# A sequence moves from paged to dense experts, and a routing beside the first expert groups

## The chip, the cores and the metric

The kernel runs on one core of one Trainium2 chip. Its time is measured on the device in microseconds (us), from the start to the end of one launch; the median of three runs before the change is 1736.71 us (1735.65 to 1741.25). One more execution was taken with the hardware profiler, and all rows below come from it.

## The reference, cut to what matters

The input x has 16 sequences of 512 tokens with 128 features. One block of an adaptive-norm transformer is computed on it, in 32-bit floats:

```python
mod = (_silu(L0_c) @ L0_wmod).reshape(16, 6, 1, -1)       # sa, ca, ga, sb, cb, gb
h = _layernorm(x) * (1 + ca) + sa
x = x + ga * attention(h)                                 # 16 heads of 8, rope, causal
h = _layernorm(x) * (1 + cb) + sb
x = x + gb * ffn(h)

# ffn, T = 16 * 512 tokens, 160 experts of 64 hidden units, the best 8 for each token
probs = sigmoid(h @ router_w.T + expert_bias)
top_w, top_idx = top_k(probs, 8)
top_w = 2.5 * top_w / (sum(top_w) + 1e-9)
combine[t, top_idx[t]] = top_w[t]
h1 = silu(einsum('th,eih->eti', h, w_gate)) * combine.T[:, :, None]
out = einsum('eti,ehi->th', h1, w_down) + silu(h @ w_gate_shared.T) @ w_down_shared.T
```

## The kernel before, in words

There is one program with five instruction streams, one for each engine, ordered by hand. Each stream works strictly in its order and waits on semaphores.

**Attention.** `program` runs `turn_a(i)` for i from -2 to 16. In turn i the row maxima of sequence i + 1 (`max_unit`) and the exponentials of sequence i (`exp_unit`, ScalarE at L720) go in pairs of units through TensorE, and `attend` multiplies with the values (L756). The first half of a turn's second stage stands in turn i for sequence i - 1. Turn 15 is the last full turn: it has exponentials but no maxima. Turn 16 has the last five pairs. `merge` puts several lists of steps into one order: each list has a start and an end as shares of the turn, and its steps are spread evenly or at given places between them; a third number says how far the engines of one step are moved apart.

**Routing.** `routing(n)` is a list of steps: `to_logits` (projection of the attention's output, residual, layer norm, router logits) and the choice of the best eight. It goes on in one of two ways. For a *paged* sequence (n < PAGED, `post`) the tokens get places in pages of 128 rows, one expert to a page, and GpSimd (POOL) writes each token's row to its eight places in `pages` with 32 indirect DMAs (`scatters`, L843). For a *dense* sequence (`weights_of`) the weights of all 160 experts are made for all tokens, cut into three bf16 parts, transposed three times and kept in `comb_T`. The list is used in parts: steps `[:HALF]` (17 of them) in one turn and `[HALF:]` in the next. `routing(15)` stands in `tail`, merged with the first 34 expert groups.

**The table of pages.** `table` loads the running page ends of all paged sequences to all partitions (SyncE, SP, L1483), counts on VectorE for each page how many experts end before it (four long operations at L1491) and stores the expert of each page (L1507). The load waits, among others, for the last but one paged sequence's scatters, since it overwrites their row buffer in `shelf`.

**Expert groups.** A group G is four pages (`b_step(G)`): 4 transposes (L1587), a copy of them, 4 products with the gate weights (L1608), silu, 4 products with the down weights (L1624) one to three groups later, and a store to `results`. There are NGRP = 152 groups; the first 40 are the first page of each expert, with packed weights, and the rest take their weights by the table. Pages are loaded once all scatters have landed (`all_scattered`, `rows_in`, L1568). Two groups of four wait for the last but one and the last quad of the attention.

**Gathers and sums.** For a paged sequence and each 128 of its tokens (a tile T, 56 of them) POOL fetches the eight results of each token with eight indirect DMAs (`gathers`, L1676). They go to one of TILES buffers `y8`, which lie in `vh`. `matmuls_at` ties each gather to the progress of TensorE: tile T's are spread over groups 52 + 2T to 54 + 2T. VectorE then weighs (`weigh`, L1686) and sums (`combine`, L1694 to L1702).

**Dense units.** A dense sequence takes 80 units of two experts each (`full_unit`): an up product FG (L1745, two records), the weights spread by FC (L1750), silu on ScalarE (L1757), their product on VectorE (L1763), a down product into FO (L1769, two records). There is one bank each for FG, FC and FO, and `full_end` adds a finished sequence to x (L1790, L1796, L1801). The list `order` puts groups, units, weighings and sums in one order: units begin at group OPEN = 63 and are spread evenly up to the last group, all but LEFT, which come after it.

Of the kernel before, what the change touches and what calls it, by code (L numbers as in the profile page):

```python
# [24 lines left out]
P = 128  # L25
# [2 lines left out]
H, HD = 16, 8  # L28
NE, TOPK, INTER = 160, 8, 64
GRP = 4  # L30
PAGED = 14
FULL = NB - PAGED
SPAN = S * TOPK // P
NPAGE = NE + PAGED * SPAN
# [3 lines left out]
WIDE = 32  # L38
# [10 lines left out]
PACK = GRP * INTER + GRP * D // 2  # L49

TAKEN = float(2 ** 18)
TILES = 7
DEEP = 8
AHEAD = 4
SWITCH = 50
LEFT = 20


class Events:
# [47 lines left out]
def build(nc, x, wts, brow, wexp, wpack, wds, const, constb, restb, constd, out):  # L107
    with ExitStack() as ctx:
# [84 lines left out]
        xn2 = sb("xn2", [P, NT, D])  # L193
        h2T = sb("h2T", [P, S])
        h2 = sb("h2", [P, NT, D])
        h2_even = shelf[:, 6:8, :].rearrange("p a t -> p (a t)").bitcast(F32).rearrange("p (t d) -> p t d", d=D)
        logit = sb("logit", [P, NT, NE])

        free_rows = sb("free_rows", [P, GRP, D])
# [624 lines left out]
            return steps  # L824

        def rows_of(n):
            return h2 if n % 2 else h2_even

        def scattered(e, n):

# [359 lines left out]
        def weights_of(n):  # L1190

            steps = to_logits(n)
            m = n - PAGED
            top, cut, choose, sig, weigh = picks(n)
            flat = logit[:, :, :].rearrange("p t (g e) -> p (t g) e", e=WIDE)

            def third(k):
                return split[:, :, :, k, :].rearrange("p t g e -> p (t g) e")

            def exps(e):  # L1200
                full_d.wait(e, "cut", m)
                full_a.done(e.activation(logit[:, :, :], logit[:, :, :], ACT.Exp, scale=-1.0), "exp")

            def sigmoid(e, t):
                if t == 0:
                    full_a.wait(e, "exp", m)
                    full_d.done(e.tensor_scalar(logit[:, :, :], logit[:, :, :], 1.0, 0.4, ALU.add, ALU.mult), "one")
                    full_d.wait(e, "one", m)
                last = e.reciprocal(logit[:, t, :], logit[:, t, :])
                if t == NT - 1:  # L1210
                    full_d.done(last, "sig")

            def combine_weights(e):
                full_d.wait(e, "w5", m)
                full_d.wait(e, "sig", m)
                for t in range(NT):
                    last = e.scalar_tensor_tensor(out=logit[:, t, :], in0=logit[:, t, :], scalar=sg_sum[:, t:t + 1],
                                                  in1=chosen[:, t, :], op0=ALU.mult, op1=ALU.mult)
                full_d.done(last, "comb")

            def part1(e):
                full_d.wait(e, "comb", m)
                full_d.done(e.tensor_copy(third(0), flat), "c1")
                full_d.wait(e, "c1", m)
                full_d.done(e.tensor_tensor(flat, flat, third(0), ALU.subtract), "r1")

            def part2(e):
                full_d.wait(e, "r1", m)
                full_d.done(e.tensor_copy(third(1), flat), "c2")
                full_d.wait(e, "c2", m)  # L1230
                full_d.done(e.tensor_tensor(third(2), flat, third(1), ALU.subtract), "c3")

            mb_b = MB[:, :].bitcast(BF16)

            def turn(e, r):
                if r == 0:
                    full_d.wait(e, "c3", m)
                else:
                    full_a.wait(e, f"cT{r - 1}", m)
                for g in range(2 * r, min(2 * r + 2, NWIDE)):  # L1240
                    for t in range(NT):
                        at = (g % 2) * S + t * P
                        last = e.transpose(mb_b[0:3 * WIDE, at:at + P],
                                           split[:, t, g, :, :].rearrange("p k e -> p (k e)"), identb)
                full_p.done(last, f"cT{r}")

            def keep(e, r):
                if r == 0:
                    e.wait_ge(s_tabd, TABDONE)
                full_p.wait(e, f"cT{r}", m)  # L1250
                g, n_g = 2 * r, min(2, NWIDE - 2 * r)
                full_a.done(e.activation(comb_T[m][:, g:g + n_g, :].rearrange("k g t -> k (g t)"),
                                         mb_b[0:3 * WIDE, 0:n_g * S], ACT.Identity), f"cT{r}")
            for part_ in (top, cut):
                steps += [{"dve": lambda e, f=part_, half=half: f(e, half)} for half in range(2)]
            steps.append({"dve": choose, "act": lambda e: [sig(e), exps(e)]})
            steps.append({"dve": weigh})
            steps += [{"dve": lambda e, t=t: sigmoid(e, t)} for t in range(NT)]
            steps += [{"dve": f} for f in (combine_weights, part1, part2)]
            steps += [{"pe": lambda e, r=r: turn(e, r), "act": lambda e, r=r: keep(e, r)} for r in range(3)]  # L1260
            return steps

        def routing(n):
            return post(n) if n < PAGED else weights_of(n)
# [126 lines left out]
        def turn_a(i):  # L1391
# [31 lines left out]
                streams.append((max_loads(i + 2, (0, 1)), 0.76, 0.92))  # L1423
            if i == NB - 1:
                streams.append(([gate_step(q) for q in range(4)], 0.05, 0.6))
                streams.append((table(), 0.5, 0.8))
                streams.append(([{"sp": picks_in}], 0.1, 0.1))
            if 2 <= i < PAGED + 2:
                streams.append((routing(i - 2)[HALF:], SECOND_AT, SECOND_LATE))
            elif i == NB:  # L1430
                streams.append((routing(i - 2)[HALF:], 0.0, 0.46, 0.6))
            if 1 <= i <= PAGED:
                streams.append((routing(i - 1)[:HALF], FIRST_AT, FIRST_LATE))
            elif i == NB - 1:
                streams.append((routing(i - 1)[:HALF], 0.53, 0.98, 0.6))
            if 3 <= i < NB:
                streams.append(paced(scatters(i - 3)[SHARE:], i, 0.0, 0.49))
            if i == NB:
                streams.append((scatters(i - 3)[SHARE:], 0.0, 0.44))
            if 2 <= i < PAGED + 2:  # L1440
                streams.append(paced(scatters(i - 2)[:SHARE], i, 0.52, 1.0))
            return merge(*streams)
# [4 lines left out]
        table_i = sb("table_i", [P, PCOL], I32)  # L1447
        ends_bc = shelf[:, :, :].rearrange("p a t -> p (a t)").bitcast(F32)
        select = c_all[0:3 * WIDE, 0:2 * S].bitcast(BF16)
        comb_T = [shelf[0:3 * WIDE, NWIDE * m:NWIDE * (m + 1), :] for m in range(FULL)]  # L1450
        arena = prob[:, :, :].rearrange("p a b -> p (a b)")
        HALFD = DEEP // 2
        BASE = [UNITS * S * h for h in range(2)]
# [4 lines left out]
        x_T = [qe[:, i, :, :].rearrange("p h t -> p (h t)").bitcast(F32) for i in range(2)]  # L1458
        h_g = [ke[:, 0, i, :].bitcast(F32) for i in range(2)] + [h_third[:, :]]
        y_sb = v_ext[:, :, :, :].rearrange("p t h d -> p (t h d)").rearrange("p (g j d) -> p g j d", g=4, j=GRP)  # L1460
        y8 = vh[:, 0:PAGED, :].rearrange("p n t -> p (n t)").rearrange("p (i k d) -> p i k d", i=TILES, k=TOPK)
        o_sb = oT[:, :, :].rearrange("p a t -> p (a t)").rearrange("p (i d) -> p i d", d=D)
        s_wl = [sem(f"s_wl{g}") for g in range(DEEP)]
        s_xl = [sem(f"s_xl{g}") for g in range(DEEP)]
# [267 lines left out]
        def full_unit(u):  # L1732

            m, j = divmod(u, PAIRS)
            v, c0 = u // 2, u % 2 * P

            def up(e):
                if u == 0:
                    e.wait_ge(s_shx, NB)
                    e.wait_ge(s_sel, 16)  # L1740
                e.wait_ge(s_dw[v % 4], 16 * (v // 4 + 1))
                wait(e, s_da, u)
                if m > 0 and j == 1:
                    e.wait_ge(s_ux, m)
                e.matmul(FG[:, :], fw[v % 4][:, c0:c0 + P], vh[:, PAGED + m, :], start=True, stop=True).then_inc(s_dg, 1)  # L1745
                wait(e, s_dm, u)
                if u == 0:
                    full_a.wait(e, "cT2", FULL - 1)
                g, k = divmod(j, WIDE // 2)
                e.matmul(FC[:, :], select[:, k * P:(k + 1) * P], comb_T[m][:, g, :], start=True, stop=True).then_inc(s_dc, 1)  # L1750

            def act(e):
                if u == 0:
                    e.wait_ge(s_pos, 5)
                e.wait_ge(s_dg, u + 1)
                wait(e, s_dm, u - 1)
                e.activation(f_h[u % 2], FG[:, :], ACT.Silu).then_inc(s_da, 1)  # L1757

            def scale(e):
                e.wait_ge(s_da, u + 1)  # L1760
                e.wait_ge(s_dc, u + 1)
                wait(e, s_dd, u - 1)
                e.tensor_tensor(f_hw[u % 2], f_h[u % 2], FC[:, :], ALU.mult).then_inc(s_dm, 1)  # L1763

            def down(e):
                e.wait_ge(s_dm, u + 1)
                if j == 0:
                    wait(e, s_ua, m)
                e.matmul(FO[:, :], fw[v % 4][:, GRP * INTER + c0:GRP * INTER + c0 + D], f_hw[u % 2],  # L1769
                         start=(j == 0), stop=(j == PAIRS - 1)).then_inc(s_dd, 1)  # L1770
            return up, act, scale, down
# [162 lines left out]
                        (weigh if kind == "weigh" else combine)(e, k)  # L1934

        def tail():
            return merge((routing(NB - 1), 0.0, 0.9, 0.6), ([b_step(G) for G in range(FIRST)], 0.02, 1.0, 0.0))

        def program(name):
            def f(e):  # L1940
# [73 lines left out]
```

## Time and profile before

| | us |
|---|---|
| median of the timed runs | 1736.71 |
| profiled execution, own time | 1723.33 |
| its span, first to last instruction | 1721.2 |

| engine | busy us | share | instructions |
|---|---|---|---|
| TensorE (PE) | 1438.9 | 84% | 12102 |
| TensorE weight loads (PEld) | 742.5 | 43% | 12102 |
| VectorE (DVE) | 1177.4 | 68% | 2990 |
| ScalarE (ACT) | 831.6 | 48% | 1715 |
| GpSimd (POOL) | 1026.5 | 60% | 1057 |

Busy shares are means over stages of different kinds: the attention turns reach to about 988 us, the expert groups begin at 998, the gathers at 1122 and the dense units at 1160. Matmuls are pipelined, and a record reaches from a matmul's start to its modelled end, so successive records overlap and a high busy share does not say that TensorE could do no more. SP and ACT rows with a q (SPq) are issues of DMAs, not their run.

### The profile page before, as it was taken

How to read it: one execution, taken by the hardware profiler on the slowest of the kernel's cores; microseconds unless marked ns; L12 is line 12 of the kernel's file. 1: busy time of each engine (PE TensorE's matmuls, PEld its weight loads, DVE VectorE, ACT ScalarE, POOL GpSimd, SP SyncE). 2: the span in 40 equal slices, each digit the busy share in tenths (PEclk: the TensorE clock that was granted, in tenths of full speed). 3: DMA queues.
4: the chain of work that ended last, by engine and by line, in shares of the span. 5: the costliest groups of instructions: out<-in, count | busy, mean ns of one | idle time of the engine just before them, and what ended most of it. 6: DMA issues, size and time to landing. Idle time of an engine off the chain costs nothing. (4 is left out here: it accounts for less than half of the span.)

```text
span 1721.2 us, 35366 instructions
## 1 busy us (share of the span) xinstructions
PE 1438.9 (84%) x12102; PEld 742.5 (43%) x12102; DVE 1177.4 (68%) x2990; ACT 831.6 (48%) x1715; POOL 1026.5 (60%) x1057
## 2 busy tenths in 40 slices
PE   5679888888888888888888589977999898998984
PEld 2234434443444344434433256653454454554531
DVE  4767998899889988998886647634444454554554
ACT  1046556655565555555555434353454454554421
POOL 2011267766776677666756500077777777777776
PEclk8589999999999999998989689998999998999997
DMA  5588766666666667666654189997897897998642
GB/s 174 148 251 247 213 190 189 194 189 175 184 198 188 171 186 202 185 174 181 198 164 124 53 295 370 318 331 240 270 300 240 262 296 230 301 291 274 204 122 72
DMA packets 264985, 369.69 MB, mean 215 GB/s; under 512 B 41207, under 2 KB 141832, under 8 KB 264680
## 3 DMA queue, kind: packets, MB, share of 16 engines
q1 hardware_dynamic: 214248, 268.81, 52.9%
q0 software_dynamic: 28672, 58.78, 11.2%
q10 hardware_dynamic: 21888, 39.86, 6.1%
q8 instruction: 97, 1.59, 0.4%
q14 instruction: 80, 0.66, 0.1%
HBM read 219.69 MB, written 147.60 MB: 213 GB/s over the span
## 5 line engine op out<-in xcount | busy, mean ns | idle before, releaser
L1676 POOL DMA_INDIRECT vh<-results,pos_all x448 | 455.5, 1017 | 246.4 <-issue 121.4
L611 DVE TENSOR_REDUCE block_max<-bank 128x4 f32<-128x512 f32 x640 | 408.5, 681 | 109.4 <-PE bank L595 82.2
L720 ACT ACTIVATE prob<-bank 128x512 f32<-128x512 f32 x640 | 347.5, 597 | 268.2 <-PE bank L705 267.7
L843 POOL DMA_INDIRECT pages<-h,pos_all x224 | 218.1, 973 | 94.8 <-issue 50.3
L843 POOL DMA_INDIRECT pages<-shelf,pos_all x224 | 218.1, 974 | 87.5 <-issue 48.2
L582 PE MATMUL bank<-km,qm 64*128 64x512 bf16 (+3 forms) x1024 | 188.7, 324 | 97.4 <-DVE block_max L611 80.8
L756 PE MATMUL bank<-prob,v_ext 128*32 128x512 f32 (+3 forms) x2048 | 215.9, 501 | 3.0 <-ACT v_ext L745 1.7
L1763 DVE TENSOR_TENSOR work<-work,bank 128x512 f32<-128x512 f32 x160 | 109.6, 685 | 120.7 <-ACT work L1757 113.2
L1686 DVE TENSOR_TENSOR vh<-vh,wts_all 128x1024 f32<-128x1024 f32 x56 | 68.7, 1227 | 168.6 <-DMA vh<-results,pos_all 168.5
L1638 ACT ACTIVATE v_ext<-bank 128x256 f32<-128x256 f32 x254 | 86.4, 382 | 189.8 <-PE bank L1624 182.4
L1757 ACT ACTIVATE work<-bank 128x512 f32<-128x512 f32 x160 | 95.5, 597 | 128.9 <-PE bank L1745 128.9
L582 PEld LDWEIGHTS bank<-km,qm 64*128 64x128 bf16 x1024 | 49.5, 95 | 248.3 <-issue 120.3
L693 PE MATMUL bank<-qe,ke 64*128 64x512 bf16 (+3 forms) x1024 | 144.8, 313 | 11.4 <-DMA ke<-k_stacks 6.4
L1587 PE MATMUL bank<-c_all,prob 128*128 128x128 f32 x608 | 101.2, 290 | 14.0 <-DMA prob<-pages 13.9
L1608 PE MATMUL bank<-qe,prob 128*64 128x128 f32 x1216 | 102.2, 290 | 5.3 <-issue 2.5
L493 POOL TENSOR_TENSOR work<-work,shelf 128x512 f32<-128x512 f32 x32 | 37.2, 1161 | 108.8 <-ACT shelf L487 108.4
L1750 PE MATMUL bank<-shelf,c_all 96*128 96x512 bf16 x160 | 62.6, 391 | 42.0 <-DVE work L1763 41.9
L693 PEld LDWEIGHTS bank<-qe,ke 64*128 64x128 bf16 x1024 | 44.0, 95 | 117.5 <-issue 70.5
L705 PE MATMUL bank<-cb_all 64*128 64x128 bf16 (+1 forms) x1280 | 94.6, 210 | 0.0
L1745 PE MATMUL bank<-vh,on_att 128*128 128x512 f32 x160 | 83.2, 602 | 1.7 <-DVE xr L1801 0.9
L1769 PE MATMUL bank<-work,on_att 128*128 128x512 f32 x160 | 84.5, 609 | 0.0
L1587 PEld LDWEIGHTS bank<-c_all,prob 128*128 128x128 f32 x608 | 64.7, 142 | 41.6 <-issue 24.3
(224 smaller groups left out, 2506.7 us busy)
## 6 DMA issues: line engine op xcount, KB each, us to landing
prob<-wexp SPq DMA_DIRECT2D x448, 96.0 KB
pages<-free_rows SPq DMA_DIRECT2D x38, 1024.0 KB
prob<-pages SPq DMA_DIRECT2D x152, 256.0 KB, 4.9
results<-v_ext ACTq DMA_DIRECT2D x152, 256.0 KB
qm<-q_stacks SPq DMA_DIRECT2D x64, 256.0 KB, 3.7
km<-k_stacks SPq DMA_DIRECT2D x64, 256.0 KB, 5.3
qe<-q_stacks SPq DMA_DIRECT2D x64, 256.0 KB, 4.0
ke<-k_stacks SPq DMA_DIRECT2D x64, 256.0 KB, 4.6
```

What stands on the lines that cost most here:

```text
L582: e.matmul(mine[:, c0:c0 + (i + 1) * P], qm[rows_, c % 2, h, i * P:(i + 1) * P], km[rows_, c % 2, h, 0:(i + 1) * P], start=(k == 0), stop= ...
L611: e.tensor_reduce(block_max[:, at, :], mine[:, :].rearrange("p (k t) -> p k t", t=P), AX.X, ALU.max).then_inc(s_mxd, 1)
L693: e.matmul(ST[g % 3][:, c0:c0 + S - j * P], ke[rows_, c % 2, h, j * P:(j + 1) * P], qe[rows_, c % 2, h, j * P:S], start=(k == 0), stop=Tru ...
L705: return e.matmul(out_, pick[rows_, :], over, start=False, stop=True, skip_group_check=True)
L720: e.activation(prob[:, slot, :], ST[g % 3][:, :], ACT.Exp, scale=SCALE).then_inc(s_exa, 1)
L756: last = e.matmul(PV[32 * g:32 * g + 32, j * P:S], v_ext[:, j, 4 * c + g, :], prob[:, (c % 2) * UNITS + u, c0:c0 + S - j * P], start=(j == ...
L843: e.indirect_dma_start(out=pages, in_=rows_of(n)[:, t, :], in_offset=None, out_offset=bass.IndirectOffsetOnAxis(ap=pos_all[:, n, t * TOPK ...
L1587: last = e.transpose(TX[:, :].rearrange("d (p q) -> d q p", q=GRP)[:, q, :], x_in[G % DEEP][:, q, :], ident)
L1608: last = e.matmul(GT[G % 2][half:half + 64, (j // 2) * P:(j // 2 + 1) * P], w_gate(G, j), x_T[G % 2][:, j * P:(j + 1) * P], start=True, st ...
L1676: e.indirect_dma_start(out=y8[:, i, k, :], out_offset=None, in_=results[0:ready(n) * GRP * P, :], in_offset=bass.IndirectOffsetOnAxis(ap=p ...
L1757: e.activation(f_h[u % 2], FG[:, :], ACT.Silu).then_inc(s_da, 1)
L1763: e.tensor_tensor(f_hw[u % 2], f_h[u % 2], FC[:, :], ALU.mult).then_inc(s_dm, 1)
```

## The change

PAGED goes from 14 to 13, so sequence 13 is dense: 13 paged and 3 dense sequences, 144 groups, 240 units, 52 tiles. Sequence 14's dense routing, but for its first step (the transposition of the attention's output and its copy), moves from turns 15 and 16 to `tail`, ahead of sequence 15's; sequence 13's second half stands in turn 15. The table of pages moves to the front of turn 15. TILES goes from 7 to 6, since the buffers y8 now have 12 sequences' room, and LEFT from 20 to 40. The row buffers of even and odd sequences change places, and the third dense sequence's weights get other tiles.

```diff
-PAGED = 14
+PAGED = 13
...
-TILES = 7
+TILES = 6
...
-LEFT = 20
+LEFT = 40
...
-        h2_even = shelf[:, 6:8, :].rearrange("p a t -> p (a t)").bitcast(F32).rearrange("p (t d) -> p t d", d=D)
+        h2_shelf = shelf[:, 6:8, :].rearrange("p a t -> p (a t)").bitcast(F32).rearrange("p (t d) -> p t d", d=D)
...
-            return h2 if n % 2 else h2_even
+            return h2_shelf if n % 2 else h2
...
-                full_a.done(e.activation(comb_T[m][:, g:g + n_g, :].rearrange("k g t -> k (g t)"),
+                full_a.done(e.activation(comb_T(m, g, n_g),
...
-                streams.append((table(), 0.5, 0.8))
+                streams.append((table(), 0.02, 0.3))
...
-            elif i == NB:
-                streams.append((routing(i - 2)[HALF:], 0.0, 0.46, 0.6))
-            if 1 <= i <= PAGED:
+            elif i == NB - 1:
+                streams.append((routing(i - 2)[HALF:], 0.0, 0.5, 0.6))
+            if 1 <= i < NB - 1:
                 streams.append((routing(i - 1)[:HALF], FIRST_AT, FIRST_LATE))
             elif i == NB - 1:
-                streams.append((routing(i - 1)[:HALF], 0.53, 0.98, 0.6))
+                streams.append((routing(i - 1)[:1], 0.55, 0.6, 0.6))
...
-            if i == NB:
-                streams.append((scatters(i - 3)[SHARE:], 0.0, 0.44))
...
-        comb_T = [shelf[0:3 * WIDE, NWIDE * m:NWIDE * (m + 1), :] for m in range(FULL)]
+        comb_rest = [xn2[:, :, :].rearrange("p t d -> p (t d)"), rows_deep[:, :, :, :].rearrange("p a b k -> p (a b k)"),
+                     page_bc[:, :, :].rearrange("p a k -> p (a k)")]
+
+        def comb_T(m, g, count=1):
+
+            if m < 2:
+                return shelf[0:3 * WIDE, NWIDE * m + g:NWIDE * m + g + count, :].rearrange("k g t -> k (g t)")
+            return comb_rest[g // 2][0:3 * WIDE, :].bitcast(BF16)[:, g % 2 * S:(g % 2 + count) * S]
...
-        y8 = vh[:, 0:PAGED, :].rearrange("p n t -> p (n t)").rearrange("p (i k d) -> p i k d", i=TILES, k=TOPK)
+        y8 = vh[:, 0:2 * TILES, :].rearrange("p n t -> p (n t)").rearrange("p (i k d) -> p i k d", i=TILES, k=TOPK)
...
-                e.matmul(FC[:, :], select[:, k * P:(k + 1) * P], comb_T[m][:, g, :], start=True, stop=True).then_inc(s_dc, 1)
+                e.matmul(FC[:, :], select[:, k * P:(k + 1) * P], comb_T(m, g), start=True, stop=True).then_inc(s_dc, 1)
...
-            return merge((routing(NB - 1), 0.0, 0.9, 0.6), ([b_step(G) for G in range(FIRST)], 0.02, 1.0, 0.0))
+            return merge((routing(NB - 2)[1:], 0.0, 0.47, 0.6), (routing(NB - 1), 0.49, 0.98, 0.6),
+                         ([b_step(G) for G in range(FIRST)], 0.02, 1.0, 0.0))
```

## Rows read from the trace of the kernel before

**Rows 1.** The page, part 2: POOL's busy tenths in 40 slices.

```profile
POOL 2011267766776677666756500077777777777776
```

**Rows 2.** The page, part 5: out<-in xcount | busy, mean ns | idle before, releaser.

```profile
L1676 POOL DMA_INDIRECT vh<-results,pos_all x448 | 455.5, 1017 | 246.4 <-issue 121.4
```

**Rows 3.** Timeline, first gather: start, us, engine line op [idle before <-releaser].

```profile
1121.97 1.03 POOL L1676 DMA_INDIRECT vh<-results,pos_all  x1 [110.11 <-PE bank L1624]
```

**Rows 4.** Windows: PE, PEld, DVE, ACT, POOL busy (x), PEclk, DMA share, GB/s.

```profile
997.60:1074.60 77.00, 69.03 (x707) 50.67 (x707) 49.37 (x111) 33.12 (x77) 1.04 (x1) 0.96 1.00 356
...
1159.20:1646.00 486.80, 448.01 (x2491) 232.75 (x2490) 239.24 (x423) 225.10 (x501) 374.28 (x370) 0.97 0.84 261
```

**Rows 5.** Waits, 1159.2 to 1646: us in total, times, longest us.

```profile
DVE vh L1686 <- DMA vh<-results,pos_all: 138.9, 42, 7.6
...
PE bank L1750 <- DVE work L1763: 36.1, 22, 9.5
```

**Rows 6.** Timeline, 1399 to 1410: three groups' transposes, the second interval's unit (L1750).

```profile
1399.94 0.65 PE L1587 MATMUL bank<-c_all,prob 128*128 128x128 f32 x4
...
1405.64 0.66 PE L1587 MATMUL bank<-c_all,prob 128*128 128x128 f32 x4
...
1406.99 0.38 PE L1750 MATMUL bank<-shelf,c_all 96*128 96x512 bf16 x1
...
1409.40 0.66 PE L1587 MATMUL bank<-c_all,prob 128*128 128x128 f32 x4
```

**Rows 7.** Timeline, 1678 to 1692: units after the last group, spreads only.

```profile
1678.08 0.38 PE L1750 MATMUL bank<-shelf,c_all 96*128 96x512 bf16 x1
...
1680.02 0.38 PE L1750 MATMUL bank<-shelf,c_all 96*128 96x512 bf16 x1
...
1689.70 0.38 PE L1750 MATMUL bank<-shelf,c_all 96*128 96x512 bf16 x1
...
1692.00 0.39 PE L1750 MATMUL bank<-shelf,c_all 96*128 96x512 bf16 x1 [0.20 <-DVE work L1763]
```

**Rows 8.** Timeline, at the second dense unit.

```profile
1172.62 0.61 PE L1750 MATMUL bank<-shelf,c_all 96*128 96x512 bf16 x1 [9.46 <-DVE work L1763]
```

**Rows 9.** Timeline, the end: last dense sequence's close, last weighing.

```profile
1696.68 0.69 ACT L1790 ACTIVATE onorm<-bank,mod 128x512 f32<-128x512 f32 x1 [1.94 <-PE bank L1769]
...
1698.12 0.69 DVE L1801 TENSOR_TENSOR xr<-xr,bank 128x512 f32<-128x512 f32 x1 [2.65 <-PE bank L1796]
...
1715.24 1.23 DVE L1686 TENSOR_TENSOR vh<-vh,wts_all 128x1024 f32<-128x1024 f32 x1 [6.47 <-DMA vh<-results,pos_all]
```

**Rows 10.** Timeline, turns 15 and 16: exponentials, two waits, first pages' load.

```profile
918.98 1.09 ACT L720 ACTIVATE prob<-bank 128x512 f32<-128x512 f32 x2 [0.84 <-PE bank L705]
...
938.82 1.10 ACT L720 ACTIVATE prob<-bank 128x512 f32<-128x512 f32 x2
...
945.80 2.55 DVE L1491 TENSOR_SCALAR_CACHE_REDUCE work<-shelf,c_all 128x2240 bf16<-128x2240 f32 x1 [6.21 <-DMA shelf<-page_ends]
...
957.08 1.12 PE L954 MATMUL bank<-c_all,xn 128*128 128x128 f32 x4 [8.50 <-DVE xn L946]
...
994.08 0.26 DVE L777 RECIPROCAL rden<-bank 128x16 f32<-128x16 f32 x1 [6.96 <-PE bank L770]
...
994.99 1.74 SPq L1568 DMA_DIRECT2D prob<-pages  x4
```

**Rows 11.** Timeline, two successive early groups.

```profile
1031.99 0.66 PE L1587 MATMUL bank<-c_all,prob 128*128 128x128 f32 x4
...
1034.02 0.66 PE L1587 MATMUL bank<-c_all,prob 128*128 128x128 f32 x4
```

**Rows 12.** Groups by line, 997.6 to 1074.6: VectorE's copies (columns as rows 2).

```profile
L1595 DVE COPY qe<-bank 128x512 f32<-128x512 f32 x34 | 23.4, 690 | 26.5 <-PE bank L1587 26.4
...
L1635 DVE COPY v_ext<-bank 128x256 f32<-128x256 f32 x32 | 13.2, 413 | 3.5 <-PE bank L1624 3.4
```

## The prediction, before the result was known

> **What bounds the kernel now.** I first read the page's 40 slices, then cut the second half of the span into stretches at the events of the code, then read single instructions in each stretch. The slices show GpSimd (POOL) idle for some four slices and then at 7 tenths in every slice to the end [rows 1]. The instructions behind that plateau are the 448 gathers of `gathers` (L1676): 1017 ns each, and most of the idle time before them is "issue", 0.30 us, which is waiting for nothing [rows 2]. The first one starts at 1121.97, after 110 us of waiting for the expert groups [rows 3]. At 1.02 + 0.30 = 1.32 us each, 448 gathers last 591 us and reach to 1713, eight before the end of the span: this chain sets the end.
>
> The stretch from group 63, the first with dense units, to the last group (1159.2 to 1646.0) shows the same from the other side: POOL 374 us busy in 486.8, TensorE (PE) 448 us, weight loads 233 us, DMA share 0.84 [rows 4]. VectorE (DVE) waits there 138.9 us for the gathers' data, and PE in turn 36.1 us for VectorE's product of a dense unit (L1750 <- L1763) [rows 5]. Four gathers are paced to one group, so a group cannot take less than 4 x 1.32 = 5.3 us; 486.8 / 91 group steps is 5.35.
>
> What would PE need alone? Between transposes of successive groups: 5.70 us with two dense units between (1399.94 to 1405.64; their rows are left out), 3.76 us with one (1405.64 to 1409.40) [rows 6]. So one more unit costs 1.94 us and a group 1.82 us. At the end, where units run without groups, they follow each other by 1.94 us too (1678.08, 1680.02) [rows 7]. Before, 49 steps have two units and 42 have one: 49 x 5.70 + 42 x 3.76 = 437 us. So PE has about 50 us of slack in this stretch, and the gathers set its length.
>
> **The change, part by part.** All sums are made on the profiled execution: span 1721.2, own time 1723.33, so 2.1 us lie around it. The median of the runs shown is 1736.71, 13.4 above; I add the difference in span to the median.
>
> *Stretch from group 63 to the end (now 562.0 us).* There are 8 groups fewer (144), 80 units more (240), 32 gathers fewer (416). 200 units, and no longer 140, are spread over 83 steps, and no longer 91: 49 steps with two units and 34 with three; 40 units are left for after the groups. PE's need: 49 x 5.70 + 34 x (5.70 + 1.94) = 539 us. The gathers' pace would be 83 x 5.3 = 440. So PE is late now and POOL waits for PE, which its pacing semaphores allow; behind a waiting gather stand only gathers, and the weighing that needs them comes a step later. To this come:
> - At the start of the stretch POOL is behind, since groups 52 to 62 pass faster than their gathers. Now PE stands 9.46 us at 1172.62, behind a VectorE that waits for gathers [rows 8]. That stays, with the second unit's wait: 12 us (bounds 5 and 18). Later it goes away, as two steps last about 13 us and their 8 gathers 10.6.
> - The sums of a tile sit on VectorE between two products. In the end zone such a unit took 2.30 us in place of 1.94 (1689.70 to 1692.00) [rows 7]. A tile comes every two steps, 42 times, and part of its 0.36 us hides under the group's 1.82 us of matmuls: 8 us, between 0 and 20.
> - Two turnovers from one dense sequence to the next within the stretch, one more than now, each with a ScalarE take, transposes and an addition like those at 1696.68: about 2 us, so 4.
> - 40 units after the last group: 40 x 1.94 = 78 us. POOL's 40 remaining gathers last 53 us and hide beneath them. TILES = 6 leaves a buffer eight groups of time and costs nothing.
> - The close: take, transposes and addition of the last dense sequence, 2.1 us, then the weighing of the last tile, its sums and the store, 6.0 us (1715.24 to 1721.2) [rows 9]: 8 us.
>
> Sum 539 + 12 + 8 + 4 + 78 + 8 = 649 us, so +87. Bounds: 628 without stalls (+66), 672 with the clock lost as it is now (0.97 in this stretch [rows 4]) and 20 us of VectorE's sums (+110).
>
> *The last full turn and the short turn after it (919.0 to 997.6, now 78.6 us).* Here the change saves. These turns have exponentials and no maxima, 50 of them in 25 pairs. For 20 us they come at 2.0 us a pair (918.98 to 938.82, ten pairs). Then VectorE stands 6.21 us for the page ends that the table needs, and PE behind it 8.50 us for the normalised rows of sequence 14 [rows 10]. SyncE (SP) could issue the load of the ends only once sequence 12's scatters had landed, and the first expert pages (994.99) only once sequence 13's had. After the change the table needs sequence 12's ends, stored a turn earlier, and sequence 11's scatters, so its load stands right behind the first exponentials' loads on SP; what queues behind it there, the next q and k stacks, is no longer held. Sequence 13's 32 scatters are gone, and sequence 14's work but for one transposition moves away. What is late next is PE and ScalarE: 25 pairs x 2.0 us is 50 us, less about 2 in the short turn, where nothing else runs then; behind the last exponential stands the last quad's product with the values and its turn, for which VectorE waits 6.96 us before its normalisation (994.08) [rows 10]. That gives 919 + 48 + 7 = 974: -24 us. Bounds: 1.5 us a pair (-35), and a second stall like the present one, because the four counts of the table (2.5 us each) now meet three reciprocals and the cuts of sequence 13 on VectorE in the first half of the turn (-12).
>
> *The first 34 groups (997.6 to 1074.6, now 77 us).* They cost 2.03 us each when nothing intervenes (1031.99 to 1034.02) [rows 11], 69 us in all; beside them today stands one dense routing, after the change nearly two. VectorE is 49.4 us busy in the 77 [rows 4], of which the groups' two copies take 23.4 and 13.2 [rows 12], so a routing has some 13; with the second it is at 62 or so of 77, and every operation that falls between a group's transposes and its copy lengthens the chain. ScalarE gets another pair of table loads. I take +6 us: today's start and routing cost 8 us over the 69. Bounds 0 (all fits VectorE's idle time) and +20 (nothing does).
>
> *At nothing:* the change of row buffers by parity, sequence 15's weights in other tiles, two zero fills fewer, 40 more loads of packed weights against 8 groups' pages, weights and stores (DMA at 0.84 of the stretch). If the DMA cover went, a load of 256 KB would still have 3.9 us, two units, to come in. Sequence 13's first half (dense where it was paged) stands in turn 14 beside the row maxima; it exchanges four index searches for one reciprocal and five small operations: about 1 us, which I leave out.
>
> Total: -24 + 6 + 87 = +69 us. Span 1790, own time 1792; beside the median 1736.7 + 69 = 1806.
>
> **Rivals.**
> 1. *The gathers stay the bound (faster).* Then 80 units go into PE's slack and 32 gathers leave: -32 x 1.32 = -42, with -24 + 6: -60, so 1677. For it: POOL is the engine that never waits and PE's weight loads fill only 48% of the stretch. The Trainium skill, "Perfetto Trace Analysis", section "Identifying the Most-Contended Engine", holds that matmul occupancy tells little of PE's headroom, that the share of weight loads is to be read, and that the most occupied engine comes first; by it POOL is the one here and this rival holds. Against it: PE's bare pace. It decides by units per step: 1.82 + 1.94 n = 5.3 gives n = 1.8; before it is 1.54, after it 2.41. Chance 0.05.
> 2. *The stalls of today stay on top of PE's work.* PE lost 50 us to VectorE in this stretch; if sums and weighing hold products back as often, +50 - 20 = 30 more: 1836. For it the waits [rows 5], against it that their releaser is the gathers' data, which will be early. Chance 0.12.
> 3. *The early gain is given back in the first groups.* Two routings at double density between 34 groups cost all of the 24 us: 1736.7 + 87 = 1824. Chance 0.13.
> 4. *The early gain is larger and cancels PE's excess.* Even -35, no cost in the first groups and no stall at all give +31: 1768. Equality with now is not reached; chance 0.02 for within 0.3%, which is about what a measurement can tell here.
>
> **How the numbers follow.** My forecast has 0.68 and runs from 1780 to 1832. The range of 8 in 10 takes in rivals 2 and 3, and below it the case that the 13.4 us between profiled execution and median do not stay, with part of the lower bound: 1766 to 1840. Faster than 0.3% below: 0.05 (rival 1). Within 0.3%: 0.02. Slower: 0.93.
>
> **What would show it.** Group 0's transposes at about 974, with no VectorE wait above some 3 us on the page ends; group 34 some 18 us earlier than now. From group 63 on, PE almost without idle time, steps of 5.70 and 7.64 us, the clock near 1.0, and POOL's idle time before L1676 put down to PE and no longer to "issue"; VectorE's 138.9 us wait for gathers nearly gone. At the end some 78 us of units alone, with the gathers over before them. I am wrong if POOL still runs gather after gather at 1.3 us with PE idle, or if three units in a step take less than 7.6 us.

## The result, and the profile after

The changed kernel takes 1825.45 us (median; 1819.1 to 1828.55), the kernel before 1737.51: a ratio of 1.0506 [1.0481, 1.053], with the 95% interval in brackets here and below. The profiled execution took 1823.76 us, its span 1822.0. Lines of the changed kernel from L1488 on are five higher than before: the gathers are L1681, the spread L1755; in the experiments' kernels some lie up to three higher still.

The page of the kernel after, part 2 (POOL's busy tenths, TensorE's clock) and part 5 (columns as in [rows 2]):

```profile
POOL 3011466676666766677640000776655666656671
PEclk8589999899998999999879999799999999999999
...
L1681 POOL DMA_INDIRECT vh<-results,pos_all x416 | 415.1, 998 | 317.6 <-PE bank L1629 104.2
...
L1691 DVE TENSOR_TENSOR vh<-vh,wts_all 128x1024 f32<-128x1024 f32 x52 | 63.5, 1220 | 21.5 <-DMA vh<-results,pos_all 21.5
```

Waits after, 1177.3 to 1725 (columns as in [rows 5]):

```profile
POOL vh L1681 <- PE bank L1774: 65.1, 84, 3.5
...
POOL vh L1681 <- issue: 49.4, 146, 1.5
```

The gathers' plateau of [rows 1] has sunk to 5 and 6 tenths. In [rows 2] the 246.4 us of idle time before gathers were the 110 us before the first one and, for most of the rest, "issue". Now TensorE ends most of it: the 104.2 us at L1629 hold the 87.8 before the first gather, and in the stretch with dense units 126.6 us are put down to TensorE (65.1 to the line shown, the rest to three others) and 49.4 to "issue". VectorE's weighing (L1691) waits 21.5 us for gathered data over the whole span; it waited 138.9 us in one stretch of it [rows 5].

Windows after: turn 15, turn 16 to group 0, groups 0 to 34, group 63 to the last group's end (columns as in [rows 4]):

```profile
923.90:978.90 55.00, 37.42 (x320) 15.45 (x316) 22.64 (x55) 28.38 (x57) 13.50 (x14) 0.77 0.28 83
978.90:994.20 15.30, 11.27 (x108) 5.34 (x109) 1.10 (x4) 7.88 (x16) 0.00 (x0) 0.89 0.56 191
994.20:1091.40 97.20, 73.81 (x749) 53.90 (x747) 63.94 (x156) 43.38 (x90) 2.05 (x2) 0.98 0.80 261
1177.30:1725.00 547.70, 536.20 (x2613) 269.72 (x2614) 263.84 (x449) 246.41 (x524) 340.96 (x340) 0.99 0.75 229
```

In the last row PE is busy 536 of 548 us; before it was 448 of 487 [rows 4]. By stages, from the starts of the same instructions in both profiled executions:

| stage | before, us | after, us | change | predicted |
|---|---|---|---|---|
| start to turn 15 | 919.0 | 923.9 | +4.9 | 0 |
| turn 15 to group 0 | 78.6 | 70.4 | -8.2 | -24 |
| groups 0 to 34 | 77.0 | 97.2 | +20.2 | +6 |
| groups 34 to 63 | 84.6 | 85.9 | +1.3 | 0 |
| group 63 to the end | 562.0 | 644.7 | +82.7 | +87 |
| span | 1721.2 | 1822.0 | +100.8 | +69 |

The spans differ by 13 us more than the medians do (87.9). Nearly all of that lies in the kernel before: its profiled execution was shorter than all of its timed ones, for a reason told in the last section.

Timeline after, a step beside dense units from one group's transposes (L1592) to the next, with its spreads (L1755):

```profile
1411.92 0.65 PE L1592 MATMUL bank<-c_all,prob 128*128 128x128 f32 x4
...
1413.27 0.38 PE L1755 MATMUL bank<-shelf,c_all 96*128 96x512 bf16 x1
...
1415.21 0.38 PE L1755 MATMUL bank<-shelf,c_all 96*128 96x512 bf16 x1
...
1417.15 0.38 PE L1755 MATMUL bank<-shelf,c_all 96*128 96x512 bf16 x1
...
1419.55 0.66 PE L1592 MATMUL bank<-c_all,prob 128*128 128x128 f32 x4
```

Three units, 7.63 us, the units 1.94 apart. From group 63 to group 143, 33 steps have three units, 30 of them of 7.63 us; 47 have two, 42 of them of 5.69 or 5.70. Two units took 5.70 us before as well [rows 6].

### The profile page after: what moved, and what is told of

Its sections match the earlier page's. It is cut to its first block and busy times, and to the rows that moved or that the text cites. A ratio compares the mean times of both kernels' runs of the same rounds, so it can differ in the third digit from the quotient of the medians.

```text
span 1822.0 us, 35942 instructions
## 1 busy us (share of the span) xinstructions
PE 1575.4 (86%) x12342; PEld 800.7 (44%) x12342; DVE 1215.9 (67%) x3020; ACT 873.1 (48%) x1768; POOL 953.5 (52%) x989
## 5 line engine op out<-in xcount | busy, mean ns | idle before, releaser
L1681 POOL DMA_INDIRECT vh<-results,pos_all x416 | 415.1, 998 | 317.6 <-PE bank L1629 104.2
L1768 DVE TENSOR_TENSOR work<-work,bank 128x512 f32<-128x512 f32 x240 | 165.1, 688 | 308.0 <-ACT work L1762 306.7
L1762 ACT ACTIVATE work<-bank 128x512 f32<-128x512 f32 x240 | 143.3, 597 | 249.3 <-PE bank L1750 249.3
L843 POOL DMA_INDIRECT pages<-shelf,pos_all x192 | 186.8, 973 | 77.1 <-issue 41.0
L1643 ACT ACTIVATE v_ext<-bank 128x256 f32<-128x256 f32 x238 | 81.1, 382 | 148.8 <-PE bank L1629 142.4
L1750 PE MATMUL bank<-vh,on_att 128*128 128x512 f32 x240 | 125.7, 606 | 4.3 <-DMA on_att<-wpack 2.1
L1774 PE MATMUL bank<-work,on_att 128*128 128x512 f32 x240 | 123.5, 595 | 0.0
L1592 PE MATMUL bank<-c_all,prob 128*128 128x128 f32 x576 | 96.8, 292 | 9.9 <-DMA prob<-pages 9.9
L1613 PE MATMUL bank<-qe,prob 128*64 128x128 f32 x1152 | 96.6, 289 | 3.8 <-DVE qe L1600 2.2
L1691 DVE TENSOR_TENSOR vh<-vh,wts_all 128x1024 f32<-128x1024 f32 x52 | 63.5, 1220 | 21.5 <-DMA vh<-results,pos_all 21.5
L1592 PEld LDWEIGHTS bank<-c_all,prob 128*128 128x128 f32 x576 | 61.9, 143 | 35.5 <-issue 23.8
L1629 PEld LDWEIGHTS bank<-prob,ke 64*128 64x128 f32 x768 | 51.6, 189 | 58.7 <-issue 49.4
```

Source lines behind the costliest of these rows:

```text
L843: e.indirect_dma_start(out=pages, in_=rows_of(n)[:, t, :], in_offset=None, out_offset=bass.IndirectOffsetOnAxis(ap=pos_all[:, n, t * TOPK ...
L1592: last = e.transpose(TX[:, :].rearrange("d (p q) -> d q p", q=GRP)[:, q, :], x_in[G % DEEP][:, q, :], ident)
L1681: e.indirect_dma_start(out=y8[:, i, k, :], out_offset=None, in_=results[0:ready(n) * GRP * P, :], in_offset=bass.IndirectOffsetOnAxis(ap=p ...
```

## Experiments

Each shows its edit against the kernel named. "Step" is the time from one group's transposes to the next group's.

**One gather of eight left out (two runs: in the kernel before, and in the one after).**

```diff
-                for k in range(TOPK):
+                for k in range(TOPK - 1):
                     matmuls_at(e, gather_beat(T, k))
...
-e.wait_ge(s_gt[i], 16 * TOPK * (T // TILES + 1))
+e.wait_ge(s_gt[i], 16 * (TOPK - 1) * (T // TILES + 1))
```

> The kernel before, but each tile fetches seven of its eight results (the eighth buffer holds old data). Theory (the gathers set the second half of the kernel before, PE has some 50 us of slack there): a step of 3.5 gathers lasts 4.6 us, under PE's 4.8, so the stretch from group 63 falls from 487 to about 445 and the whole by 40 to 60 us, to 1680 to 1700. Rival (PE is the bound already in the kernel before): 0 to -8 us.

> The changed kernel, with seven of eight gathers likewise. Theory (PE sets it from group 63 on): steps stay at 5.70 and 7.63 us; only the wait at the first units, about 10 us, can go: 0 to -12 us, 1813 to 1825. Rival (the gathers still set it): -52 x 1.3 = -68 us, about 1757.

Measured: 1676.54 us in the kernel before (ratio 0.9671 [0.9626, 0.9716]), 1825.64 in the one after (1.0511 [1.0449, 1.0574], against 1.0506 for that kernel itself). Timeline of the kernel before with seven gathers, two groups' transposes and the unit between:

```profile
1403.50 0.66 PE L1587 MATMUL bank<-c_all,prob 128*128 128x128 f32 x4
...
1404.85 0.38 PE L1750 MATMUL bank<-shelf,c_all 96*128 96x512 bf16 x1
...
1407.26 0.66 PE L1587 MATMUL bank<-c_all,prob 128*128 128x128 f32 x4
```

and VectorE's weighing on its page, part 5 (columns as in [rows 2]):

```profile
L1686 DVE TENSOR_TENSOR vh<-vh,wts_all 128x1024 f32<-128x1024 f32 x56 | 68.3, 1219 | 18.4 <-DMA vh<-results,pos_all 18.3
```

VectorE waits 18.3 us for gathered data over the whole span, where it waited 168.5 in the kernel before: the gathers now come in time, and PE keeps its own pace. All 40 steps with one unit take 3.76 us, 45 of 48 with two 5.69 or 5.70; from the transposes of group 63 to those of the last group it takes 432 us in place of 476. PE's bare pace for these 88 steps is 48 x 5.70 + 40 x 3.76 = 424 us; the 437 of the prediction counts three places more. So the gathers did bound the kernel before, by some 60 us. In the kernel after the same cut, 52 gathers, moves nothing: there the bound has changed hands.

**Down products at half their width (both kernels).**

```diff
-                e.matmul(FO[:, :], fw[v % 4][...], f_hw[u % 2],
+                n_c = S if j == 0 else S // 2
+                e.matmul(FO[:, 0:n_c], fw[v % 4][...], f_hw[u % 2][:, 0:n_c],
```

> The kernel before, but all down products of a dense unit except a sequence's first take 256 of the 512 tokens, 0.43 us of PE less in each of 160 units. Theory (gathers set it): within 5 us of the kernel before. Rival (PE sets it already): 160 x 0.43 = -68 us, about 1669.

> The changed kernel with the same halved down products, 240 units. Theory (PE sets it; the chain from silu to product keeps a unit at 1.5 to 1.65 us): steps of 4.9 to 5.1 and 6.4 to 6.8 us, -60 to -95 us, 1730 to 1765, and POOL's waits for PE shrink. Rival (gathers set it): within 5 us of the changed kernel.

Measured: 1734.92 us in the kernel before (0.9984 [0.9956, 1.0011], no change), 1796.47 in the one after (1.0365 [1.0319, 1.041]): 29 us less than the changed kernel, where 60 to 95 were expected. Timeline of the kernel after with half products, two steps, with the spreads and, in the first, one unit's round (up products L1750, silu L1762):

```profile
1403.22 0.66 PE L1592 MATMUL bank<-c_all,prob 128*128 128x128 f32 x4
...
1404.58 0.38 PE L1755 MATMUL bank<-shelf,c_all 96*128 96x512 bf16 x1
...
1405.52 1.10 PE L1750 MATMUL bank<-vh,on_att 128*128 128x512 f32 x2
...
1406.45 0.38 PE L1755 MATMUL bank<-shelf,c_all 96*128 96x512 bf16 x1
...
1406.65 0.60 ACT L1762 ACTIVATE work<-bank 128x512 f32<-128x512 f32 x1 [1.28 <-PE bank L1750]
...
1407.39 1.10 PE L1750 MATMUL bank<-vh,on_att 128*128 128x512 f32 x2
...
1408.33 0.38 PE L1755 MATMUL bank<-shelf,c_all 96*128 96x512 bf16 x1
...
1410.31 0.66 PE L1592 MATMUL bank<-c_all,prob 128*128 128x128 f32 x4
...
1415.51 0.66 PE L1592 MATMUL bank<-c_all,prob 128*128 128x128 f32 x4
```

The same lightening of PE is worth nothing before and 29 us after (in the profiles 644.7 falls to 608.9 us from group 63 to the end), so PE sets the pace after. Its size shows a second floor. Steps of three units take 7.09 us here and of two 5.20, which is 0.54 and 0.50 less; that makes some 0.4 for the first unit of a step, and further units still come every 1.87 us, only 0.07 sooner than 1.94, with a quarter of their big products' columns gone. What then holds them shows in the rows: an up product fills FG's only bank for 1.10 us (1405.52), silu reads it for 0.60 (1406.65), and 0.14 after its end (1407.25) the next up product begins (1407.39), for it waits in the code for that silu. This round is 1.87 us, only 0.07 below PE's own 1.94; VectorE's product and the spread are not in it. No run gave FG a second bank.

**The page ends' load and the counts later (both kernels).**

```diff
-                streams.append((table(), 0.02, 0.3))
+                steps_t = table()
+                streams.append((steps_t[:1], 0.02, 0.06))
+                streams.append((steps_t[1:], 0.22, 0.45))
```

with sequence 13's second half spread to 0.62 and sequence 14's first step at 0.66 to 0.7; in the kernel before, in place of 0.5 and 0.8, the load at 0.5 to 0.55 and the counts at 0.8 to 0.99.

> The changed kernel with the table's load where it is and the four counts later (at 0.22 to 0.45 of the last full turn, sequence 13's second half stretched to 0.62). Theory (the turn's gain was lost because VectorE stood 8.0 us for the load, with the gate steps and normalisations behind it): that wait goes, the first group comes 6 to 9 us sooner after the turn's start, the time falls by as much, to about 1817. Rival (the counts' own 10 us on VectorE hold the turn): within 2 us of the changed kernel.

> The kernel before with the table's load at 0.5 of the last full turn, as it was, and its counts at 0.8 to 0.99. Theory (VectorE's 6.2 us wait for the load, and PE's 8.5 us behind it, delay the expert groups and with them the chain of gathers, which sets the end): the first group comes 4 to 9 us sooner and the end as much, about 1730. Rival (the last scatters, not the turn, release the first groups): within 2 us.

The stall that this is about, from the timeline of the kernel after:

```profile
926.70 0.32 SPq L1488 DMA_DIRECT2D shelf<-page_ends  x1
...
934.49 2.38 DVE L1496 TENSOR_SCALAR_CACHE_REDUCE work<-shelf,c_all 128x2080 bf16<-128x2080 f32 x1 [8.04 <-DMA shelf<-page_ends]
...
940.81 1.09 ACT L720 ACTIVATE prob<-bank 128x512 f32<-128x512 f32 x2 [9.70 <-PE bank L705]
...
953.56 0.60 ACT L720 ACTIVATE prob<-bank 128x512 f32<-128x512 f32 x1 [8.17 <-PE bank L705]
```

and the same place with the later counts:

```profile
930.55 0.32 SPq L1490 DMA_DIRECT2D shelf<-page_ends  x1
...
938.38 2.38 DVE L1498 TENSOR_SCALAR_CACHE_REDUCE work<-shelf,c_all 128x2080 bf16<-128x2080 f32 x1 [1.35 <-DMA shelf<-page_ends]
```

In both the counts start 7.8 us after the load's issue (926.70 to 934.49, 930.55 to 938.38). In the kernel after VectorE comes to its first count at once and stands 8.04 us, and the exponentials 9.70 us with it. They stand another 8.17 us later, when VectorE works through counts, reciprocals and cuts with hardly a pause (934.49 to 951.4). With the counts later VectorE stands 1.35 us at the first one. Turn 15 goes from 55.0 to 47.9 us, and turn 15 to group 0 from 70.4 to 63.1. The total is 1822.95 us (1.0491 [1.0448, 1.0533]), not to be told from 1.0506: the stage gained what was expected, the 6 to 9 us in the total are not shown, and the first 34 groups took 99.9 us in that execution.

In the kernel before the like edit makes 1730.04 us, 0.9968 [0.9949, 0.9987]: the fastest kernel here that computes everything. Its turn 15 falls from 53.6 to 48.1, but turn 15 to group 0 only from 78.6 to 77.1 and not by the 4 to 9 us expected, for there POOL is next. Where the 6.8 us of the total come from is not shown: from turn 15 to the end the profile has 804.0 us, and 802.2 before. Timeline of that kernel, the last of sequence 13's scatters and the first pages' load behind them:

```profile
991.53 0.96 POOL L843 DMA_INDIRECT pages<-h,pos_all  x1 [0.30 <-issue]
992.79 0.96 POOL L843 DMA_INDIRECT pages<-h,pos_all  x1 [0.30 <-issue]
...
995.09 1.74 SPq L1570 DMA_DIRECT2D prob<-pages  x4
```

The scatters run back to back, 1.26 us each, and SP can load the first pages only behind them. With sequence 13 dense those scatters are gone, and sequence 14's routing has left these turns; there the later counts give 63.1 in place of 77.1. So the change did free this place, and the wait for the page ends hid about half of it.

**Sequence 14's routing back in turns 15 and 16 (kernel after).**

```diff
-                streams.append((routing(i - 1)[:1], 0.55, 0.6, 0.6))
+                streams.append((routing(i - 1)[:HALF], 0.53, 0.98, 0.6))
+            if i == NB:
+                streams.append((routing(i - 2)[HALF:], 0.0, 0.46, 0.6))
...
-            return merge((routing(NB - 2)[1:], 0.0, 0.47, 0.6), (routing(NB - 1), 0.49, 0.98, 0.6),
+            return merge((routing(NB - 1), 0.0, 0.9, 0.6),
```

> The changed kernel with sequence 14's routing back in the last full turn and the short turn, as before the change, and sequence 15's alone beside the first groups. Theory (the second routing beside the first 34 groups made them 97 us and not 77): they take 76 to 79 us again; the turns before them, 70 us now, get longer by 5 to 15, since VectorE already has the table and sequence 13 there; net -5 to -15 us, 1810 to 1820. Rival (the first groups are slow for another reason, as a transfer): they stay above 90 us and the whole gets slower by 5 to 15.

Measured: 1820.53 us, 1.049 [1.0457, 1.0523]. The first 34 groups fall from 97.2 to 73.5 us and turn 15 to group 0 rises from 70.4 to 86.3: 23.7 for 15.9. So the move alone is no gain; 8 us in the profile is its cost, though the totals can't tell 1820.5 from 1825.5. The +83 from group 63 on are not of the move: that stretch takes 644.7 us here too.

**What lengthens the first groups (kernel after, three single executions).** The gate values' reciprocals cut to 8 of 160 columns; the exponentials of these routings exchanged for silu, which the groups use, so that no table has to be loaded between; both.

```diff
-                last = e.reciprocal(logit[:, t, :], logit[:, t, :])
+                c = NE if m == 0 else 8
+                last = e.reciprocal(logit[:, t, 0:c], logit[:, t, 0:c])
...
-                A_.done(e.activation(sg[:, :, :], v8[:, :, :], ACT.Exp, scale=-1.0), "sig")
+                kind = ACT.Exp if n <= PAGED else ACT.Silu
+                A_.done(e.activation(sg[:, :, :], v8[:, :, :], kind, scale=-1.0), "sig")
...
-                full_a.done(e.activation(logit[:, :, :], logit[:, :, :], ACT.Exp, scale=-1.0), "exp")
+                kind = ACT.Exp if m == 0 else ACT.Silu
+                full_a.done(e.activation(logit[:, :, :], logit[:, :, :], kind, scale=-1.0), "exp")
```

> The changed kernel, but the gate values' reciprocals of sequences 14 and 15 are taken of 8 of 160 columns (the rest of these weights is left out). It takes some 8 x 1.0 us of work from VectorE in the first 34 groups and nothing else. Theory A (group copies stand in line behind long VectorE operations): those 34 groups go from 97.2 to 88-91 us. Rival B (ScalarE's table loads, or TensorE's own in-order steps, set the length): 95-97, no change beyond 2 us. Total 0 to -9 us against the changed kernel.

> The changed kernel, but in sequences 14's and 15's dense routing the exponentials are replaced by the function that the groups use (their weights are wrong by it), so that ScalarE loads no table there: four loads of 1.28 us fewer between the first 34 groups. Theory A (VectorE's operations alone are the cause): 96-97 us, at most 1 us less. Rival B (a table load delays the groups' silu and copies on ScalarE, and TensorE with them): 97.2 goes to 91-94. Total 0 to -6 us.

> Both edits together. If both causes add, 97.2 goes to 83-87 us; if VectorE alone, 88-91; if neither, above 94, and then the in-order steps of the routing on TensorE, which wait for another engine between two groups, are what is left. Total 0 to -14 us.

Measured for groups 0 to 34: 98.7, 95.5 and 91.7 us (totals 1828.17, 1825.14, 1820.4, beside 1736.72 for the kernel before). The windows of the first and of the third:

```profile
998.00:1096.70 98.70, 78.70 (x748) 57.68 (x746) 57.16 (x156) 43.29 (x90) 2.05 (x2) 0.91 0.81 263
```

```profile
996.90:1088.60 91.70, 72.31 (x749) 52.70 (x747) 56.69 (x156) 38.32 (x86) 2.05 (x2) 1.00 0.85 278
```

Four profiles with this stage unchanged have 97.1 to 99.9 us, so the first 34 groups of one execution say little within 3 us; single steps say more. Up to group 30 the first run was 2.9 us ahead of the kernel after (81.2 for 84.1); then it lost 4.4 in four steps, three of them at a clock of 0.50 to 0.61 where the kernel after had 1.00. The second and the third have the last four steps of the kernel after and were 1.7 and 5.5 us ahead. So both causes together are worth some 5.5 of the 23.7 us by which this stage exceeds that with one routing (73.5). Neither VectorE's long operations nor the table loads are the main cause.

What remains shows in the timeline: the routing's two turns of split weights (L1243), first in the kernel with one routing beside the groups, PE's and one ScalarE row:

```profile
1075.38 0.66 PE L1594 MATMUL bank<-c_all,prob 128*128 128x128 f32 x4
...
1075.88 0.61 PE L1243 MATMUL bank<-cb_all,on_att 128*96 128x128 bf16 x8
...
1076.58 1.02 ACT L1252 ACTIVATE xn<-bank 96x1024 bf16<-96x1024 bf16 x1 [0.70 <-PE bank L1243]
...
1077.65 0.66 PE L1594 MATMUL bank<-c_all,prob 128*128 128x128 f32 x4
...
1078.14 0.61 PE L1243 MATMUL bank<-cb_all,on_att 128*96 128x128 bf16 x8
```

and in the kernel after:

```profile
1081.95 0.66 PE L1592 MATMUL bank<-c_all,prob 128*128 128x128 f32 x4
...
1082.52 0.65 PE L1243 MATMUL bank<-cb_all,on_att 128*96 128x128 bf16 x8
...
1083.27 1.02 ACT L1252 ACTIVATE xn<-bank 96x1024 bf16<-96x1024 bf16 x1 [0.81 <-PE bank L1243]
...
1084.34 0.65 PE L1243 MATMUL bank<-cb_all,on_att 128*96 128x128 bf16 x8 [1.17 <-ACT xn L1252]
...
1086.15 0.66 PE L1592 MATMUL bank<-c_all,prob 128*128 128x128 f32 x4
```

PE's waits in front of a routing's products (columns as in [rows 5]), two of nine lines for the kernel after, 994.2 to 1091.4, and one of two for the kernel with one routing, 1016.6 to 1090.1:

```profile
PE bank L974 <- ACT vh L962: 2.9, 2, 1.5
...
PE bank L1243 <- ACT xn L1252: 1.2, 1, 1.2
```

```profile
PE bank L918 <- ACT on_att L911: 0.6, 1, 0.6
```

With one routing, one of its PE steps falls into one group; ScalarE's copy (1.02 us) runs while PE does the rest of the group, the next L1243 finds it done, and the step takes 2.27 us in place of 2.03. At double density two such steps fall into one group, PE stands in its order behind ScalarE, and the step takes 4.20. In the kernel after eleven of 34 steps hold PE work of a routing and take 2.6 to 4.7 us; their excess over 2.03 adds up to 18.4 us, and it is 18.4 again in the run with both causes removed. With one routing there are eight such steps, with an excess of 2.7. So 15.7 of the 23.7 us lie in these steps: PE's waits in front of a routing's products are 10.6 us in place of 0.8, and the second routing's own products make most of the rest. That the density of the steps is the main cause is read from these rows; no run took it away by itself.

**Gathers paced two groups earlier (kernel before).**

```diff
-            return 52 + 2 * T
+            return 50 + 2 * T
```

> The kernel before with each tile's gathers, weighing and sums two groups earlier (first at group 50). Theory (the chain of gathers from its first to the end of the kernel sets the time): the chain starts two groups, about 5 us, earlier and the end as much, 1731 to 1734. Rival (PE's units set the end): no change.

Measured: 1739.84 us, 1.0024 [1.0, 1.0047]. Timeline, the first gather:

```profile
1137.75 1.03 POOL L1676 DMA_INDIRECT vh<-results,pos_all  x1 [114.72 <-DMA results<-v_ext]
```

It starts no earlier (128.1 us after group 0's transposes; 124.4 before), and its releaser is now the landing of the groups' results, not TensorE's progress as in [rows 3]. An earlier pace alone did not start the chain of gathers sooner.

## Why the prediction was right or wrong

The forecast was 1806 us, slower than before by 69; it is 88 by the medians. Its stages did not all hold.

- *The bound moves from the gathers to TensorE* (from group 63 to the end, 649 us forecast, 644.7 measured): right, and shown by the pairs of runs. Step times were as forecast (5.70, and 7.63 for 7.64), the clock was 0.99, the waits for gathers went. Over the 80 steps to group 143 (537.5 us), 47 x 5.70 + 33 x 7.63 = 519.7 is PE's pace; of the other 18 the first stall is 9.6 (a step of 17.26 us; put at 12), two turnovers of 2.54 make 5 (put at 4), and some 3 are left for the sums (put at 8). Its bounds were added up a little wrong: without stalls its terms make 629 us and not 628, at the top some 678 and not 672; the measured time lies between them either way.
- *Rival 1, the gathers stay the bound.* It fell. The Trainium skill, "Perfetto Trace Analysis", section "Identifying the Most-Contended Engine", would have TensorE's headroom judged by its share of peak FLOPs and by the busy share of weight loads, and the engine with the highest occupancy taken first. The weight loads fill 49% of the stretch after, below POOL's 62%, and still it is TensorE whose work moves the time; before, with 48% against POOL's 77%, the same reading named the right engine. So for the weight loads the measurement decides against the rule here, and the share of peak FLOPs was not worked out. What told it was the bare pace of a step with one unit and with two [rows 6].
- *Turns 15 and 16, -24 us.* Wrong: -8.2, outside the bounds (-35 to -12). The step that failed is "its load stands right behind the first exponentials' loads", from which the end of the 6.21 us wait was taken. The load did go early, but the counts were moved to the front with it, and the load takes 7.8 us to land; the prediction has no term for that. So VectorE stands 8.04 us at a new place, at the front of the turn. The trace before shows such a landing time already, behind this row:

```profile
940.02 0.32 SPq L1483 DMA_DIRECT2D shelf<-page_ends  x1
```

  Its first count started at 945.80 [rows 10], 5.8 us behind the issue, so nearly all of the 6.21 us was the load on its way, and not its late issue. The bound for "a second stall like the present one" has the counts among sequence 13's work at the right place, but comes to 12 us, where 15.8 were lost. With the counts later the stage takes 63.1 us: -15.5, two thirds of what was forecast. The rest is the pace of the exponentials: turn 15 takes 47.9 us there for 20 pairs, 2.4 us each and not 2.0, while turn 16 with what follows it takes 15.2, as forecast.
- *First 34 groups, +6 us.* The term was mis-sized: +20.2, at its upper bound of +20. The prediction counted VectorE's time and asked whether it fits. It was 64 of 97 us busy, and it did fit. What it left out is the distance between the steps of a routing: at one step to a group the round trip from TensorE to ScalarE and back is hidden, at two it stands on TensorE's order. 15.7 us lie in such steps, and some 5.5 go with VectorE's reciprocals and the table loads.
- *Rival 3, the early gain is given back in the first groups* (1824): its time is nearer to 1825.45 than the forecast's 1806, and the early stages did give no gain: -8 against +20. But it had a gain of 24 cancel a cost of 24, and that it comes within 2 us is in part luck: the +12 of these stages and the 13 us of the last point nearly cancel. The forecast had only its largest term right.
- *Rival 2, today's stalls stay on top* (1836): fell. PE is busy 536 of 547.7 us, and VectorE's only wait for gathered data in this stretch is one of 6.5 us at the start. *Rival 4*, a larger early gain (1768), fell with the -8.2.
- *"13.4 us between profiled execution and median" were carried over as an offset.* That held for the kernel before only: the kernel after shows 1823.76 profiled and 1825.45 in the median. The -8 and +20 against -24 and +6 account for a miss of 30 us upwards by the spans; the sum on the median took back 12 to 13 of them, which is luck and not part of its reasoning.

## What to carry to other kernels

When work is given to an engine that waits, add up that engine's bare pace, from steps with one and with two of its units, and compare it with the pace of the present bound: here that gave the length of the stretch within 1%. A load moved forward gained nothing here, as its reader was moved with it; a reader wants the load's landing time in other work ahead of it. And work that is interleaved with a tight loop is to be priced by the distance between its dependent steps too, and not only by whether its busy time fits.

## What the runs showed of the hardware

Attention turns 3 to 13, the same code each time, come in two lengths. Windows after: two neighbouring turns, then two slices of the longer one, then two of the shorter at the same place (columns as in [rows 4]):

```profile
295.10:354.30 59.20, 50.72 (x509) 24.69 (x513) 50.11 (x148) 32.50 (x65) 39.62 (x42) 0.90 0.62 179
354.30:411.20 56.90, 47.78 (x509) 23.57 (x513) 50.32 (x148) 32.42 (x65) 39.67 (x42) 0.95 0.65 187
...
330.00:335.00 5.00, 3.58 (x44) 2.32 (x43) 4.90 (x20) 4.40 (x10) 3.73 (x4) 1.00 0.76 289
335.00:340.00 5.00, 4.97 (x27) 2.09 (x26) 1.80 (x3) 2.98 (x6) 4.20 (x5) 0.50 0.89 250
...
389.00:394.00 5.00, 3.58 (x46) 2.48 (x44) 4.90 (x19) 4.40 (x10) 3.72 (x4) 1.00 0.60 225
394.00:399.00 5.00, 4.55 (x46) 2.44 (x48) 2.82 (x6) 3.04 (x6) 4.20 (x5) 1.00 0.87 237
```

In the long turn TensorE is granted half its clock (1.2 of 2.4 GHz) for a stretch in mid-turn (0.50); the short turn keeps 1.00 at the same place. In the slice ahead PE was busy 3.58 of 5 us in both, so these rows do not show what makes the difference. The long turns then come every second turn, in most executions five or six of them and three in the profiled one after; the profiled execution before had two of 58.4 us, and that of the kernel after with half products none. So the start of turn 15 lies between 914 and 930 us over the runs, whichever kernel it is. Four profiles of the kernel before with edits that act later than this have 927.7 to 930.4, and its own has 919.0. That would be 9 to 11 of the 13 us between its profiled execution and its median, if its timed executions had the long turns too; they left no trace. So stages are compared here and not spans.

A table load of ScalarE took 1.28 us in every row here, and taking four away shortened the first groups by 1.7 us in one execution, less than their own 5.1: most of it was hidden.
